# Other places for the down-weight chunks, gate/up loads, filler rows and layer norms in a routing pipeline

### What does this kernel compute?

```python
x = x + xattn(layernorm(x), ctx, ctx)      # 32 query heads, 8 key heads, 64 keys
h = layernorm(x)
shared = sigmoid(h @ gate.T) * ((silu(h @ sg.T) * (h @ su.T)) @ sd.T)
probs  = softmax(h @ router_w.T)           # 64 experts
top_vals, top_idx = top_k(probs, 8)        # then normalised to sum 1
for e in range(64):                        # each: 256 -> 2*64 -> 256
    g, u = split(h @ gate_up[e].T)
    out += ((silu(g) * u) @ down[e].T) * weight_of_token[e]
x = x + out + shared
```

### What does the change do?

Each of the steps 1 to 16 now handles one down chunk, the last three steps none. SyncE issues the load of a chunk ahead of the keys of the same turn. The cast moves from the end of ScalarE's step to a place ahead of the first exponential, and the subtraction from behind the maximum of the router logits to ahead of it. Gate/up chunks are loaded three at a time in steps 0 to 3 and one at a time in steps 4 to 7 instead of one per step. The filler rows go out in steps 8 to 15 instead of 4 to 11. The first layer norms of the tile groups 1 and 2 are both done at the end of step 0 and those of group 3 at the end of step 1, where they were at the ends of steps 0, 1 and 2.

```diff
--- before.py
+++ after.py
@@ -257,7 +257,8 @@
         block = ctx.enter_context(nc.Block())
 
         LAG = 4
-        split = [0, 1, 1, 1] + [1, 0, 0, 1] * 3 + [2, 2, 2, 1]
+        later_norms = [(1, 2), (3,)]
+        split = [0] + [1] * T + [0] * (LAG - 1)
         chunks = [list(range(sum(split[:s]), sum(split[:s + 1]))) for s in range(T + LAG)]
         parts = lists.rearrange("(n e r) c -> n r e c", n=8, r=CAP)
 
@@ -273,32 +274,30 @@
 
             sp.dma_start(acc[:, 0:QT, :], x_tiles[:, 0:QT, :]).then_inc(x_in[0], 16)
             sp.wait_ge(const_q, 1)
-            for s in range(T + LAG):
-                if s < T:
-                    u = s % 2
-                    if s >= 2:
-                        sp.wait_ge(*pe_t.past(s - 2, "t3"))
-                    for j in range(4):
-                        sp.dma_start(keys[u][32 * j:32 * j + 32, :, j, :], keys_in[s, 32 * j:32 * j + 32]
-                                     ).then_inc(key_in[u], 16)
-                    if s >= 2:
-                        sp.wait_ge(*pe_v.past(s - 2, "weighed"))
-                    sp.dma_start(vals[u][:, :, :, :], vals_in[s]).then_inc(val_in[u], 16)
+            for s in range(T):
+                for c in chunks[s + 1]:
+                    if s >= 1:
+                        down_rows(c)
+                u = s % 2
+                if s >= 2:
+                    sp.wait_ge(*pe_t.past(s - 2, "t3"))
+                for j in range(4):
+                    sp.dma_start(keys[u][32 * j:32 * j + 32, :, j, :], keys_in[s, 32 * j:32 * j + 32]
+                                 ).then_inc(key_in[u], 16)
+                if s >= 2:
+                    sp.wait_ge(*pe_v.past(s - 2, "weighed"))
+                sp.dma_start(vals[u][:, :, :, :], vals_in[s]).then_inc(val_in[u], 16)
                 if s == 0:
                     sp.dma_start(w_fs[:, :, :], shared_in).then_inc(small_in, 16)
                     sp.dma_start(w_sd[:, :], shared_down).then_inc(small_in, 16)
-                    for c in chunks[0]:
+                    for c in chunks[1]:
                         down_rows(c)
-                if s + 1 < T + LAG:
-                    for c in chunks[s + 1]:
-                        down_rows(c)
-                if s < T:
-                    sp.dma_start(w_gu[:, s * EC:(s + 1) * EC, :, :], gate_up[:, s * EC:(s + 1) * EC]
+                    sp.wait_ge(const_fill, 1)
+                for n in range(3 * s, 3 * s + 3) if s < 4 else range(8 + s, 9 + s) if s < 8 else []:
+                    sp.dma_start(w_gu[:, n * EC:(n + 1) * EC, :, :], gate_up[:, n * EC:(n + 1) * EC]
                                  ).then_inc(gu_loaded, 16)
-                if 4 <= s < 12:
-                    if s == 4:
-                        sp.wait_ge(const_fill, 1)
-                    sp.dma_start(parts[s - 4, 0:P],
+                if s >= 8:
+                    sp.dma_start(parts[s - 8, 0:P],
                                  filler[:, :].rearrange("p (o c) -> p o c", o=1).broadcast_to([P, E // 8, ROW])
                                  ).then_inc(filled, 16)
             sp.wait_ge(filled, 8 * 16)
@@ -353,6 +352,9 @@
                                          accum_out=esum[:, e:e + 1]).then_inc(*act_e.up("exp"))
                     act.wait_ge(*act_e.past(e, "minus"))
                     nc.scalar.activation(sg[:, :], sg[:, :], ACT.Ln, bias=1.0).then_inc(*act_e.up("plus"))
+                for n in chunks[s]:
+                    act.wait_ge(dn_loaded[n % 2], n // 2 * 16 + 16)
+                    nc.scalar.copy(w_dn[:, n * EC:(n + 1) * EC, :], dn_in[n % 2][:, :, :]).then_inc(*act_dn.up("high"))
                 if c is not None:
                     exps(c, 0)
                 if e is not None:
@@ -405,13 +407,11 @@
                         act.wait_ge(*act_e.past(d - 1, "sig"))
                         act.wait_ge(*dve_g.past(d - 1, "hid"))
                     nc.scalar.copy(lg[:, :], ps_lg).then_inc(*act_l.up("copy"))
-                if s + 1 < UR:
-                    norms(s + 1)
+                for q in later_norms[s:s + 1]:
+                    for n in q:
+                        norms(n)
                 if a is not None and a + 1 < T:
                     tokens(a + 1)
-                for n in chunks[s]:
-                    act.wait_ge(dn_loaded[n % 2], n // 2 * 16 + 16)
-                    nc.scalar.copy(w_dn[:, n * EC:(n + 1) * EC, :], dn_in[n % 2][:, :, :]).then_inc(*act_dn.up("high"))
             act.preload_act_table(ACT.Silu)
 
         @block.tensor
@@ -642,18 +642,19 @@
                     dve.tensor_tensor(q_m[:, :, :, :], q_t[b % 2][:, :, :, :],
                                       ps_q[:, :].rearrange("p (b g s) -> p b g s", b=2, g=G), ALU.add
                                       ).then_inc(*dve_m.up("sum"))
-                if s + 1 < UR:
-                    norms(s + 1)
-                if d is not None:
-                    dve.wait_ge(*act_l.past(d, "copy"))
-                    if d >= 1:
-                        dve.wait_ge(*act_e.past(d - 1, "exp"))
-                    dve.tensor_reduce(nlmax[:, :], lg[:, 0:E], AX, ALU.max, negate=True).then_inc(*dve_l.up("max"))
+                for q in later_norms[s:s + 1]:
+                    for n in q:
+                        norms(n)
                 for n in chunks[s]:
                     dve.wait_ge(*act_dn.past(n, "high"))
                     rest = w_dn[I:P, n * EC:(n + 1) * EC, :]
                     dve.tensor_tensor(rest, dn_in[n % 2][I:P, :, :], rest.bitcast(F32), ALU.subtract
                                       ).then_inc(*dve_dn.up("low"))
+                if d is not None:
+                    dve.wait_ge(*act_l.past(d, "copy"))
+                    if d >= 1:
+                        dve.wait_ge(*act_e.past(d - 1, "exp"))
+                    dve.tensor_reduce(nlmax[:, :], lg[:, 0:E], AX, ALU.max, negate=True).then_inc(*dve_l.up("max"))
 
             dve.wait_ge(*pe_tab.past(0, "count"))
             dve.tensor_copy(cnt[:, :], ps_tab[0:E, 2 * TILES:2 * TILES + 1]).then_inc(*dve_tab.up("count"))
```

More of the change, by code:

```diff
@@ L644, in _ @@
                                       ).then_inc(*dve_m.up("sum"))
-                if s + 1 < UR:
-                    norms(s + 1)
+                for q in later_norms[s:s + 1]:
+                    for n in q:
+                        norms(n)
+                for n in chunks[s]:
+                    dve.wait_ge(*act_dn.past(n, "high"))
+                    rest = w_dn[I:P, n * EC:(n + 1) * EC, :]
+                    dve.tensor_tensor(rest, dn_in[n % 2][I:P, :, :], rest.bitcast(F32), ALU.subtract
+                                      ).then_inc(*dve_dn.up("low"))
                 if d is not None:
@@ L651, in _ @@
                     dve.tensor_reduce(nlmax[:, :], lg[:, 0:E], AX, ALU.max, negate=True).then_inc(*dve_l.up("max"))
[L652 to L656, removed]
             dve.wait_ge(*pe_tab.past(0, "count"))
```

### What does the profiler show before the change?

The page is one execution under the profiler, slowest core; times in us unless marked ns, Lnnn a source line. Parts: engine busy times, 40 slices in busy tenths (PEclk is TensorE's granted clock), DMA queues, the critical chain, the costliest instruction groups (busy, mean ns, idle before and its releaser), DMA issues. The chain is left out here.

```text
span 581.0 us, 15349 instructions
## 1 busy us (share of the span) xinstructions
PE 446.3 (77%) x2918; PEld 331.7 (57%) x2919; DVE 353.4 (61%) x1706; ACT 321.7 (55%) x986; POOL 319.9 (55%) x346
## 2 busy tenths in 40 slices
PE   3668898896989744219889999999989989805886
PEld 1334443453444322109878898888888988803665
DVE  3565576566476644516667777777777777703565
ACT  2345556555446443307667677777776767603553
POOL 4001577577467655724677777777777777740000
PEclk9898899899889966558899999999999999956999
DMA  9123689869656644426666766666666654108995
GB/s 281 71 92 99 215 279 342 272 226 307 199 177 210 214 145 149 139 82 194 177 186 176 210 189 204 183 190 194 186 191 188 192 161 114 39 0 285 377 415 225
DMA packets 72641, 112.93 MB, mean 194 GB/s; under 512 B 13002, under 2 KB 56218, under 8 KB 72608
## 3 DMA queue, kind: packets, MB, share of 16 engines
q1 hardware_dynamic: 53360, 74.21, 42.4%
q0 software_dynamic: 15360, 34.66, 16.3%
q10 hardware_dynamic: 3888, 3.67, 1.9%
HBM read 66.85 MB, written 54.00 MB: 208 GB/s over the span
## 5 line engine op out<-in xcount | busy, mean ns | idle before, releaser
L809 POOL DMA_INDIRECT results<-experts_made,experts_goes x192 | 187.4, 976 | 76.9 <-DVE experts_junk L914 33.8
L747 POOL DMA_INDIRECT lists<-route_row,route_pos x128 | 126.4, 987 | 118.1 <-DVE acc L637 48.8
L866 PE MATMUL experts_ps_gu<-w_gu,experts_rows_t 128*128 x768 | 126.0, 287 | 0.2
L866 PEld LDWEIGHTS experts_ps_gu<-w_gu,experts_rows_t 128*128 128x128 f32 x768 | 101.9, 193 | 5.6 <-issue 1.4
L888 ACT COPY experts_rows_t<-experts_ps_t 128x256 f32<-128x256 f32 x192 | 71.8, 374 | 40.2 <-PE experts_ps_t L858 40.1
L899 ACT COPY experts_made<-experts_ps_o 128x256 f32<-128x256 f32 x192 | 71.5, 372 | 26.7 <-PE experts_ps_o L876 18.1
L858 PE MATMUL experts_ps_t<-ident,experts_rows 128*128 128x128 f32 x384 | 75.3, 279 | 12.6 <-DMA experts_rows<-lists 12.6
L430 PE MATMUL route_ps_s<-route_keys,route_q_t 128*128 128x512 f32 x128 | 73.3, 702 | 10.8 <-issue 6.4
L875 PE MATMUL experts_ps_o<-w_dn,experts_hid_hi 128*128 x192 | 73.2, 381 | 7.4 <-DVE experts_hid_lo L920 6.4
L852 PE MATMUL experts_ps_h<-ident,experts_hid 128*128 128x128 f32 x192 | 53.5, 279 | 12.7 <-DVE experts_hid L926 7.8
L926 DVE TENSOR_TENSOR experts_hid<-experts_silu,experts_ps_gu 128x128 f32<-128x128 f32 x192 | 54.0, 281 | 12.9 <-ACT experts_silu L893 9.0
(11 more groups left out here) (136 smaller groups left out, 623.4 us busy)
## 6 DMA issues: line engine op xcount, KB each, us to landing
experts_rows<-lists SPq DMA_DIRECT2D x192, 136.0 KB
got<-results SPq DMA_DIRECT2D x32, 512.0 KB, 6.9
lists<-route_filler SPq DMA_DIRECT2D x8, 1088.0 KB
route_dn_in<-in_down SPq DMA_DIRECT2D x16, 512.0 KB, 4.1
w_gu<-in_gate_up SPq DMA_DIRECT2D x16, 512.0 KB
results<-experts_made,experts_goes POOLq DMA_INDIRECT x192
route_keys<-in_keys SPq DMA_DIRECT2D x64, 32.0 KB
route_vals<-in_vals SPq DMA_DIRECT2D x16, 128.0 KB, 2.3
```

The source lines that it names most:

```text
L747: pool.indirect_dma_start(out=lists, out_offset=bass.IndirectOffsetOnAxis(ap=pos[u][:, j:j + 1], axis=0), in_=row[u][:, :], in_offset=None ...
L809: pool.indirect_dma_start(out=results, out_offset=bass.IndirectOffsetOnAxis(ap=goes[u][:, 0:1], axis=0), in_=made[u][:, :], in_offset=None ...
L866: mm = pe.matmul(ps_gu[1 - b][:, :], rows_t[1 - b][:, c, :], w_gu_flat[:, bass.ds(e + c * P if c else e, P)], start=c == 0, stop=c == CH - 1)
```

### How long did it take before?

| | |
|---|---|
| time, median of 3 | 578.78 us (575.3 to 581.05) |
| profiled execution: its time, its span | 582.89 us, 581.0 us |
| mean granted TensorE clock, share of full | 0.912 |
| PE, DVE, ACT, POOL busy in the span | 446.3, 353.4, 321.7, 319.9 us |
| scatters of routing (L747) | 128, 126.4 us busy, mean 987 ns |
| casts of down chunks (L414) | 16, 16.3 us busy, mean 1039 ns |
| subtractions of down chunks (L655) | 16, 19.4 us busy, mean 1228 ns |
| first and last subtraction begin at | 23.2 and 242.1 us |

### Did it help?

Change in run time: -5.4%.

| | before | after |
|---|---|---|
| time, median | 578.12 us (575.3 to 581.05) | 548.11 us (546.92 to 548.84) |
| ratio, 95% interval | | 0.9464 (0.9412 to 0.9516) |
| span of the profiled execution | 581.0 us | 546.9 us |
| first scatter of the routing begins | 56.15 us | 51.46 us |
| last scatter of the routing begins | 250.88 us | 218.59 us |

The kernel is 5.4% faster, 30 us. The last scatter begins 32.3 us earlier, so 32.3 of the 34.1 us between the two profiled executions lie in the routing stage. The starts of the groups of eight scatters, one group per token tile, split it: the first group starts 4.7 us earlier; from the first to the 13th group, the twelve steps in which the pipeline runs full, it takes 126.1 us instead of 145.4 (19.2 less); from the 13th group to the last scatter 41.0 instead of 49.4 (8.4 less).

What follows compares the result with a forecast made beforehand. The routing step loop, a chain from the attention sum through TensorE, ScalarE and back, was taken as the bound. Chunks 15 us, norms 3 and the last four steps 7 to 8, about 25 us, gave 554 us, range 545 to 566.

Steps and rivals of the forecast that it cites:

- two gaps: Routing step: VectorE idles 2.20 us before the logits' maximum, ScalarE 1.84 us before the first exponential; cast and subtraction should hide there.
- The price of a chunk, about 2 us: Routing steps: a step with a down chunk takes 12.67 us against 10.48 without, read from the key loads.
- 15 us were set for the chunks of all the pipelined steps: Steps 1 to 15: nine chunks at about 2 us, 18 us less, 15 counted since steps 1 and 2 also do norms.
- one key wait of 4.5 us: Routing stage: one wait for keys of 4.5 us may stay after the change.
- the strongest way to a slower kernel: Eight filler steps: load and filler bursts make keys late, 4.5 us each, 36 us, ending near 590 us; slower: 0.02.
- Chunks out of the last four steps, 7 to 8 us: Last four routing steps: seven chunks leave, where 7 subtractions of 1.23 us stand in the open; 7 to 8 us less.
- Layer norms out of step 2, 3 us: Routing step 2: layer norms leave it, 3 us less.
- That steps cannot fall much below 10.5 us: Routing steps: GpSimd needs 8 scatters of about 1.27 us a step, 10.2 us, so about 10.5 us is the floor.

### Why was the prediction right?

The main cause: the cast and the subtraction of each down chunk stood at the end of the step, in the chain that carries one step to the next; put into idle time, with their loads issued a step earlier, they cost nothing. The changed kernel with only the cast and the subtraction put back took 593.01 us instead of 548.11, and each step 13.7 us instead of 10.5; with only the loads of the down chunks late again it took 584.19 us. Done alone on the kernel before, the new places with the earlier loads gave 16.5 of the 30 us; spreading the chunks over steps 1 to 16 and the new order of the other loads gave the rest (9.5 and 5.5 us, each read from a kernel with that part taken back).

- **That the chunk work would fit into two gaps: right.** VectorE's idle time before the maximum of the logits went from 2.20 to 0.95 us, ScalarE's before the first exponential from 1.84 to 0.91 us, and steps with a chunk take the 10.48 us of steps without.
- **The price of a chunk, about 2 us: too low.** It was read from one step (12.67 against 10.48 us), but the steps behind are longer too: in the kernel before, two chunks in a row made three intervals of the keys 12.67, 12.45 and 11.75 us instead of 10.48, 5.4 us for two chunks. With a chunk at the old place in every step each step costs 3.2 us more: 1.21 us of waiting for the cast and 1.22 us of subtraction stand between the maximum and the next step's reciprocal, and TensorE's wait for the attention output follows. From the first to the 13th group of scatters the kernel gained 19.2 us where 15 us were set for the chunks of all the pipelined steps; the order of the loads, the next point, has a share in that.
- **The order of the gate/up loads and fillers was left out of the sum; it brought 5.5 us.** With only that order taken back the kernel took 553.57 us, and every other step of those that carry both a gate/up load and a filler was 1.6 to 1.9 us longer; TensorE waited 5.9 us in four waits before the score matmuls. That late keys cause these waits is a reading, the profile does not name the transfer. The prediction let one key wait of 4.5 us stay; the two such waits, 6.4 us, both went. The same order was named as the strongest way to a slower kernel (keys late in each of the eight filler steps, 590 us); in the changed kernel TensorE has no such wait.
- **Chunks out of the last four steps, 7 to 8 us: the size near, the mechanism only half.** With only the old split put back the kernel took 557.61 us, 9.5 us more. But at their new place the subtractions were already hidden there; what remained was ScalarE waiting for chunks, 8.2 us in the whole stage: 4.15 for the second of two chunks that pass through two buffers in one step, and 4.07 for the first, of which 3.12 in step 16, whose load that kernel issued late.
- **Layer norms out of step 2, 3 us: wrong.** With the norms put back the kernel took 547.6 us (ratio to the kernel before 0.9442, that of the changed kernel 0.9464, intervals overlap). The first scatter even began at 48.96 us, 2.5 us earlier than with the norms moved, but that goes with the clock: in the changed kernel TensorE was granted 0.52 of its full clock on average from 26 to 36 us, nearly all of it at the lower level, 1.2 GHz, and the weighted sum there took 1.94 us instead of the 1.07 us of the full 2.4 GHz; with the norms put back it was 1.00 in that stretch. With only the old split put back, thus with the norms moved and the same work up to the first scatters apart from one chunk load at 44 us, it was 1.00 too, and the first scatter began at 48.11 us. At the full clock the norms in step 2 thus cost some 0.9 us of start (one execution each). The lead of 2.5 us did not last: with the norms put back the clock fell earlier at the end (0.66 against 1.00 from 175 to 180 us), and the last scatter began only 0.5 us earlier. What made the clock differ is open: in both kernels TensorE had been busy 13.2 of the first 26 us.
- **That steps cannot fall much below 10.5 us, because GpSimd needs 10.2: the number right, the reason not shown.** The steps did not fall below 10.48 us, and from its first to its last scatter the changed kernel takes 167.1 us for 128 scatters, 1.31 us each, with 1.9 us of waits for positions. But 10.48 us is the step of the loop itself: the kernel before had it in steps without a chunk while GpSimd stood idle (positions at 79.79 and 90.28 us, GpSimd idle for 0.61 us before the scatters of the second), and in the changed kernel the scatters begin 0.46 to 0.60 us behind the cast that writes the positions over the first 13 tiles, a lag that does not grow. The two limits lie on top of each other; neither was moved alone.

The sum, 25 us, was made of 15, 3 and 7 to 8; measured are 16.5 for the places with their loads, 0 for the norms, 9.5 for the split and 5.5 for the order of the loads. That the forecast of 554 us came near 548.11 is in part luck: a term too much and a term left out cancelled in part.

### What carries over to other kernels?

Work that only has to be done at some time (a cast of weights, a low half) belongs ahead of an instruction that waits anyway, not behind the last one of the step: look for the idle time in brackets on its engine, and move its load a step earlier in the same change, else the wait only moves to the new place. Read the price of such work over several steps, since a delay in a loop runs into the step behind. An engine that works back to back in the result, as GpSimd does here, need not be what sets the step: see whether its lag behind the work that feeds it grows. Here it does not; the loop's own step (10.48 us) and GpSimd's eight scatters (10.5 us) are equal, so a next gain would have to shorten both.

### What did the runs show of the hardware?

A scatter that starts while VectorE is in the midst of a subtraction is held up until the subtraction has ended. Timeline of the changed kernel, and of the kernel before where two subtractions follow each other (205.28 to 207.69 us):

```profile
124.99 0.96 POOL L748 DMA_INDIRECT lists<-route_row,route_pos  x1 [0.30 <-DVE acc L637]
125.54 1.22 DVE L651 TENSOR_TENSOR w_dn<-route_dn_in,w_dn 64x1024 fp32r<-64x1024 f32 x1
126.25 1.34 POOL L748 DMA_INDIRECT lists<-route_row,route_pos  x1 [0.30 <-issue]
127.90 0.96 POOL L748 DMA_INDIRECT lists<-route_row,route_pos  x1 [0.30 <-issue]
```

```profile
205.28 2.41 DVE L655 TENSOR_TENSOR w_dn<-route_dn_in,w_dn 64x1024 fp32r<-64x1024 f32 x2 [0.72 <-ACT w_dn L414]
205.30 0.96 POOL L747 DMA_INDIRECT lists<-route_row,route_pos  x1 [0.31 <-issue]
206.57 1.97 POOL L747 DMA_INDIRECT lists<-route_row,route_pos  x1 [0.30 <-issue]
```

The first subtraction ends at 126.76 us and the scatter 0.83 us later, at 127.59; the pair ends at 207.69 us and the scatter 0.85 us later, at 208.54. A scatter with no subtraction beside it takes 0.96 us (the first of a run 1.12), and so do those that start ahead of a subtraction (124.99 us) or together with it (205.30 us). In all eight kernels a scatter that starts 0.27 to 1.02 us into a single subtraction ends 0.82 to 0.85 us behind it. So in 13 steps of the changed kernel one scatter is 0.28 to 0.50 us longer, 0.38 in the rows above, and with it eight of them fill 10.5 us, the whole step: the slack of 0.35 us (0.65 us of idle time instead of 0.30) that GpSimd had in a step without a chunk is used up. The Trainium skill, page "SBUF — State Buffer", section "Who interferes with whom", says that a VectorE instruction with two inputs in SBUF contends with a GpSimd instruction that reads SBUF; its section "SBUF: two separate sides" adds that whichever starts first holds the ports for the whole instruction. By that rule, the subtraction of `dn_in` and `w_dn`, both in SBUF, blocks a scatter that reads its positions there, and these traces agree, with 0.38 and 1.01 us. The other direction does not show here: 13 of the 16 subtractions of the changed kernel start while a scatter that began earlier still runs, and all 16 take 1.22 us.
